# Gathers of the experts' results in order of choice, with one semaphore for each half of a step

### Which function is being tuned?

```python
def _L0_ffn_ref(x, scale, gate_w, gate_b, w1, b1, w2, b2):
    ...
    vals, idx = jax.lax.top_k(g, K)
    w = jax.nn.softmax(vals, axis=-1) / K
    full_w = jnp.zeros((T, E), jnp.float32).at[jnp.arange(T)[:, None], idx].set(w)
    h = jnp.einsum('th,ehf->tef', t, w1) + b1
    h = _swiglu(h)
    y = jnp.einsum('tei,eih->teh', h, w2) + b2
    out = jnp.einsum('teh,te->th', y, full_w) * K
    return x + out.astype(x.dtype).reshape(Bx, Sx, Hx)
...
    h = h + _L0_ffn_ref(_layernorm(h, axis=-1), ...)
    h = h + _L1_attn_ref(_layernorm(h, axis=-1), ...)
    h = h + _L1_ffn_ref(_layernorm(h, axis=-1), ...)
```

### What does the change do?

A step's gathers go by choice, then image (before: by image, then choice). Each step has two semaphores, one for choices 0 and 1 (eight gathers) and one for choices 2 and 3. The mixing waits for the first ahead of choice 0 and for the second ahead of choice 2. The number of gathers, where they are placed among the roots, and the mixing itself are as before.

```diff
+PAIR = TOPK // 2
+
+
 def collected(nc, pool, dram, S, it, c0, c1):
 
     if it >= 2:
         pool.wait_ge(S.mixed, G * TOPK * (it - 1))
     for c in range(c0, c1):
-        j, k = c // TOPK, c % TOPK
+        j, k = c % G, c // G
         nc.gpsimd.indirect_dma_start(
             out=S.yk[:, it % 2, j, k, :], out_offset=None, in_=dram.ys[it // X.steps],
-            in_offset=bass.IndirectOffsetOnAxis(ap=S.place[:, it * G + j, k:k + 1], axis=0)).then_inc(S.got[it], 16)
+            in_offset=bass.IndirectOffsetOnAxis(ap=S.place[:, it * G + j, k:k + 1], axis=0)).then_inc(S.got[it][k // PAIR], 16)
 
 
 def mixed(nc, dve, S, it, k):
 
-    if k == 0:
-        dve.wait_ge(S.got[it], 16 * G * TOPK)
+    if k % PAIR == 0:
+        dve.wait_ge(S.got[it][k // PAIR], 16 * G * PAIR)
     for j in range(G):
...
-        S.sent, S.got = ([ctx.enter_context(nc.semaphore(f"{n}{i}")) for i in range(STEPS)] for n in ("sent", "got"))
+        S.sent = [ctx.enter_context(nc.semaphore(f"sent{i}")) for i in range(STEPS)]
+        S.got = [[ctx.enter_context(nc.semaphore(f"got{i}_{p}")) for p in range(TOPK // PAIR)] for i in range(STEPS)]
```

### Where does the old version spend its time?

The page is one execution under the profiler, slowest core; times in us unless marked ns, Lnnn a source line. Parts: engine busy times, 40 slices in busy tenths (PEclk is TensorE's granted clock), DMA queues, the critical chain, the costliest instruction groups (busy, mean ns, idle before and its releaser), DMA issues.

```text
span 945.1 us, 15033 instructions
## 1 busy us (share of the span) xinstructions
PE 820.5 (87%) x4950; PEld 570.5 (60%) x4950; DVE 499.8 (53%) x1247; ACT 305.1 (32%) x571; POOL 366.4 (39%) x237
## 2 busy tenths in 40 slices
PE   7998994699989999989989698888989989978891
PEld 4565683357767777756766465454656656656551
DVE  4465446524644444658685675266572672662410
ACT  1122321113333333333434245523453343343110
POOL 3017888786830287857878110011010010000000
PEclk9999555659999999998989799876999999999996
DMA  8831113335542344435111000000000000000000
GB/s 239 246 117 51 36 28 72 78 79 121 120 125 84 85 119 114 110 78 164 32 28 36 8 1 1 1 1 0 1 1 1 6 10 0 4 12 1 14 2 15
DMA packets 81396, 52.96 MB, mean 56 GB/s; under 512 B 42942, under 2 KB 76719, under 8 KB 80305
## 3 DMA queue, kind: packets, MB, share of 16 engines
q1 hardware_dynamic: 27042, 29.63, 11.0%
q0 software_dynamic: 40960, 11.98, 7.0%
q10 hardware_dynamic: 13328, 10.49, 3.9%
HBM read 29.53 MB, written 21.69 MB: 54 GB/s over the span
## 4 chain that ended last, share of the span: by engine, by line
PE 66%; DVE 12%; POOL 8%; issue 5%; DMA 3%; ACT 3%; DVEq 0%; ACTq 0%; SPq 0%; POOLq 0%
PE ex_up L1161 7%; PE ex_up L1162 6%; POOL work L230 5%; PE ex_yp L1184 3%; PE ex_yp L1185 3%; PE ps L2335 3%; PE ps L2240 3%; PE ps L1382 2%; PE ps L1384 2%; POOL xs_scratch L219 2%; PE ps L1383 2%; PE ps L2249 2%; DMA work<-ys_scratch,place 2%; PE ps L1377 2%; PE a_ps L399 2%
## 5 line engine op out<-in xcount | busy, mean ns | idle before, releaser
L230 POOL DMA_INDIRECT work<-ys_scratch,place x64 | 152.4, 2381 | 84.1 <-DMA ys_scratch<-ex_yb 53.7
L219 POOL DMA_INDIRECT xs_scratch<-e_t,e_routed x64 | 152.8, 2388 | 40.8 <-issue 28.4
L1268 DVE TENSOR_SCALAR ex_bb<-ex_up 128x384 f32<-128x384 f32 x44 | 24.6, 559 | 114.1 <-PE ex_up L1162 98.1
L1161 PE MATMUL ex_up<-e_wa,ex_x 128*128 x176 | 76.5, 517 | 7.7 <-issue 3.7
L1162 PE MATMUL ex_up<-e_wb,e_ex_x 65*128 x176 | 75.0, 508 | 0.0
L2546 POOL TENSOR_SCALAR f_veps<-f_mv 113x4 f32<-113x4 f32 x12 | 2.3, 193 | 173.7 <-DVE f_mv L2609 173.7
L1223 ACT ACTIVATE ex_sg<-ex_up 128x384 f32<-128x384 f32 x44 | 21.6, 490 | 108.4 <-PE ex_up L1162 108.4
L1162 PEld LDWEIGHTS ex_up<-e_wb,e_ex_x 65*128 65x128 f32 x176 | 34.9, 198 | 25.2 <-issue 3.0
L2494 ACT ACTIVATE f_pT<-ps 113x452 f32<-113x452 f32 x48 | 26.2, 546 | 64.2 <-PE ps L2249 64.1
L1161 PEld LDWEIGHTS ex_up<-e_wa,ex_x 128*128 128x128 f32 x176 | 31.0, 196 | 25.8 <-issue 13.2
L1184 PE MATMUL ex_yp<-e_wa,ex_a 128*128 x176 | 43.2, 327 | 0.8 <-ACT ex_yb L1230 0.8
(11 more groups left out here) (385 smaller groups left out, 1951.4 us busy)
## 6 DMA issues: line engine op xcount, KB each, us to landing
ys_scratch<-ex_yb ACTq DMA_DIRECT2D x44, 192.0 KB, 5.1
ex_xb<-xs_scratch SPq DMA_DIRECT2D x86, 96.0 KB, 5.0
xs_scratch<-e_zeros SPq DMA_DIRECT2D x62, 96.0 KB, 4.8
e_wa<-in_wa SPq DMA_DIRECT2D x4, 1152.0 KB
e_wb<-in_wb SPq DMA_DIRECT2D x4, 576.0 KB
e_wa<-in_patches SPq DMA_DIRECT2D x4, 432.0 KB, 9.4
out<-H SPq DMA_DIRECT2D x4, 339.0 KB
w4a<-in_w4a SPq DMA_DIRECT2D x1, 1216.0 KB
```

The lines of the kernel that those rows point to most:

```text
L219: nc.gpsimd.indirect_dma_start(out=dram.xs, out_offset=bass.IndirectOffsetOnAxis(ap=S.pos[:, j, k:k + 1], axis=0), in_=S.t[:, j, :], in_of ...
L230: nc.gpsimd.indirect_dma_start(out=S.yk[:, it % 2, j, k, :], out_offset=None, in_=dram.ys[it // X.steps], in_offset=bass.IndirectOffsetOnA ...
L1161: mm(o, x1[:, p % 3, t], S.wa[:, bass.ds(w, 2 * I)], start=True, stop=False)
```

### How long did it take before?

| | |
|---|---|
| median of three runs | 943.15 us (941.58 to 949.47) |
| profiled execution: its own time, its span | 947.09 us, 945.1 us |
| mean granted clock of TensorE | 0.896 |
| busy: PE, DVE, ACT, POOL | 820.5, 499.8, 305.1, 366.4 us |
| the gathers (L230, POOL), 64 of them | 152.4 us busy, mean 2381 ns, first starts at 323.9, last at 517.8 us |
| idle of DVE before the mixing (L243) for a gather | 9.1 us in 2 waits |

### What happened to the run time?

Change in run time: -0.6%.

The changed kernel took 938.20 us (median of 19 runs, 933.74 to 943.87) beside 944.15 us of the kernel before (19 runs, 940.94 to 954.26). The ratio is 0.994, with a 95% interval of 0.992 to 0.9959: 3.9 to 7.6 us less. Runs of one kernel are up to 13 us apart, so a few microseconds show only in many runs, or in a stretch of the trace.

What follows compares the result with a forecast made beforehand. Between 446 and 531 us the chain of waits was taken to run through GpSimd's gathers. Gains of 4.8 us (second half of step 3's mixing) and 0.5 us (TensorE) gave 943.15 - 5.3 = 937.9 us, range 933.0 to 945.0.

Steps and rivals of the forecast that it cites:

- The wait falls on the second half of the mixing: VectorE's mixing: only choices 2 and 3 wait for the last gather; step 2 saves 1.89 us, step 3's second half 4.8 us.
- the forecast's whole sum: Whole kernel: 4.8 us from step 3's earlier second half and 0.5 us from TensorE, 5.3 us together.
- GpSimd gains almost nothing: GpSimd, step 2's root: it waited only 0.24 us beyond its gathers, so step 3's last gather still starts at about 517.6.
- TensorE's surplus: TensorE behind step 3's mixing: its unit comes up to 8.5 us sooner, of which an estimated 0.5 us survives.
- The total: Whole kernel: the time after the change, predicted at 937.9 us, within 933.0 to 945.0.
- The way to the other side: GpSimd's gathers: each change of semaphore pauses, a second pause of about 3.6 us per step, about 945 us; 3 in 10.

Runs made afterwards that it cites:

- the three experiments: The changed kernel with the mixing waiting for both semaphores, 947.66 us; with GpSimd's pause put back, 941.26 us; with one semaphore per step and the whole wait, 946.48 us.

### Why was the prediction right, and where its steps missed?

Some words first. A gather is one of the 16 indirect loads by which GpSimd fetches the experts' results of a step; the mixing is VectorE's weighted adding of them, choices 0 and 1 as its first half, 2 and 3 as its second. The root is GpSimd's work on a step's variance; it waits for VectorE's statistics, which follow the mixing, and five of step 3's gathers stand ahead of step 2's root and eleven behind it. The stretch runs on VectorE from the additions just ahead of step 2's mixing to step 3's normalized values (n_x): 65.93 us before, 57.95 after.

The main cause: the mixing of a step no longer stands still as a whole for the step's last gather. With the two semaphores kept, but the mixing waiting for both ahead of choice 0, the kernel took 947.66 us beside 944.53 (ratio 1.0031, 1.0009 to 1.0053), and VectorE waited again 1.64 and 5.95 us; with the waiting by halves the kernel took 938.20 us beside 944.15 (ratio 0.994, 0.992 to 0.9959). The forecast of 937.9 us rested on this mechanism.

- **The wait falls on the second half of the mixing (held).** The forecast took 4.8 us for step 3: the first half of the mixing, a softmax and the update of H move ahead of the last gather's landing, 531.03 - 526.25 before the change. After it, choices 0 and 1 began at 516.55 us, choices 2 and 3 at 522.63 us behind a wait of 1.23 us. Step 2 waited 1.89 us before and not at all after. In kernels alike in order and pauses the half wait is worth 5.14 us of the stretch (64.95 with one semaphore for each step, 59.81 with the waiting by halves and the pause put back), where the forecast's whole sum was 5.3.
- **GpSimd gains almost nothing, so the last gather starts as late as before (wrong).** The forecast put the 1.89 us that step 2 saves at nothing for GpSimd. From the start of the additions ahead of step 2's mixing to the start of step 3's last gather there were 43.09 us before (517.84 - 474.75) and 40.71 after (514.70 - 473.99): 2.38 us sooner. The forecast held GpSimd to its five gathers ahead of the root, which with a pause of 3.96 us ended just before the root. The pause went away with the change, the gathers ended 1.59 us before the root, and the root could follow VectorE's earlier statistics, 12.37 us behind the additions instead of 14.35 (489.10 - 474.75): 1.98 us. The other 0.40 us are one gather that took 2.77 us in the trace before. With the pause put back by an explicit wait the last gather started after 42.55 us, and the stretch took 59.81 us instead of 57.95.
- **The size of the sum (too small in the stretch).** The second half's start moved by 7.64 us against the additions ahead of step 2's mixing (531.03 - 474.75 = 56.28 before, 522.63 - 473.99 = 48.64 after), not by 4.8. The 2.84 us more are the last gather's 2.38 us earlier start and its 0.5 us shorter way to the mixing (8.41 us before, 517.84 to 526.25; 7.93 after, 514.70 to 522.63). That way was 7.85 to 7.95 us in the three experiments too, with and without the half wait, so the 0.5 us are not its work. The term for TensorE's surplus, put at 0.5 us, measured 0.34 us (9.65 us from the second half to n_x before, 9.31 after), but with the whole wait this piece took 8.74 us in one kernel and 9.75 in another, so no trace shows that term apart from such differences. Together the stretch of this pair of traces gained 7.98 us where 5.3 were forecast.
- **The total (in part luck).** Over 19 runs of each kernel the medians differ by 5.95 us, 3.9 to 7.6 by the interval, close to the forecast of 5.3 while one of its terms was too small. Why the median gains less than the stretch of this pair is not shown. The traces have one candidate: between the roots of steps 0 and 1, ahead of the stretch, the trace before took 36.38 us at a granted clock of 0.91, and the four kernels in the new order took 37.93 to 39.39 us at 0.82 to 0.87, 1.6 to 3.0 us more. With one trace of each kernel it is open whether the change does that or whether the trace before is an exception; if the change does it, it would also explain why the kernel that waits for both halves was slower than the kernel before.
- **The way to the other side: a second pause in each step (did not come).** The forecast gave 3 in 10 to a pause at each change of semaphore, which would have brought about 945 us. There are now twice as many changes of semaphore, and the pauses ahead of the second gathers of steps 1, 2 and 3, 4.41, 2.03 and 3.96 us before, are gone (0.30 us each, as between any two gathers). Idle time ahead of step 2's first gather stands in both kernels, 2.27 us before and 1.86 after; its cause was not looked for. With one semaphore for 16 gathers and the new order the pauses were back, 4.03, 2.19 and 3.76 us. The count of 16 gathers, or of 16 in a ring, does not make the pause by itself either: the changed kernel issues the same 16 between the same two points.
- **GpSimd free of its pause is worth little by itself.** Without the pause, but with the whole wait, the root idled 3.56 us for VectorE's statistics, and the last gather started 42.42 us behind the additions, against 42.48 us in the kernel with one semaphore for each step, which has the pauses. The missing pause pays (1.86 us of the stretch, by one pair of traces) only beside the half wait, since that brings the statistics forward.

A half has a semaphore of its own, and not a smaller count on the common one. The Trainium skill, "DMA: Bandwidth & Descriptors", section "Why a DMA increments its semaphore by 16 and not by 1", states that with two transfers in flight on one semaphore a count can be reached before the earlier of them has fully landed, since the later one's increments help to fill it. No run here shows what a partial count would do.

### What carries over to other kernels?

When a consumer takes its input in parts with other work between them, order the producer's transfers by the parts, give each part a semaphore, and put each wait ahead of its own part. The gain is not the whole wait that the profile shows: 7.19 us stood ahead of step 3's mixing, and the work that could slip in front of the last landing was 4.8 us. The larger part of what the stretch gained above that came from an earlier last transfer (2.38 us). Before writing "the producer won't come sooner", look at each of its own pauses and ask what makes it.

### What did the runs show of the hardware?

An indirect load's row in the profile is not its duration: the row on GpSimd is 2.36 us, and the data lands a median of 7.4 us after the issue (7.3 to 8.1 in the trace after). The Trainium skill, "Perfetto Trace Analysis", section "DMA Instruction — SWDGE (GPSIMD)", says that the profiler's end of such an instruction is the last descriptor written, not the end of the movement; this trace agrees, and the mixing of step 3 was released 7.93 us after the last gather's start (514.70 to 522.63).

GpSimd paused ahead of a gather that waits for nothing in the program, and the pause depended on how gathers are spread over semaphores. With 16 gathers to one semaphore the second gather of step 3 came 0.7 us after the last gather of step 2 had released the mixing (477.79 and 478.47 before the change; 479.83 and 480.51 with the order by choice alone). With eight gathers to a semaphore the second gather followed the first after 0.30 us. Something in the issue of indirect transfers seems to wait for an older semaphore's full count. It does not hold the first gather of a step, which started before the landing in the kernel before:

```profile
472.15 2.36 POOL L230 DMA_INDIRECT work<-ys_scratch,place  x1 [0.30 <-issue]
478.47 2.36 POOL L230 DMA_INDIRECT work<-ys_scratch,place  x1 [3.96 <-issue]
```

A reading that fits both kernels is that room for a new transfer is given free when the semaphore of the transfer 17 places earlier is complete. For the first gather of step 3 that is the last one of step 1, long landed; for the second it is the first one of step 2, whose semaphore with 16 on it is complete only when the last gather of step 2 lands, and with eight on it long before. That is only argued; the number was not varied.
